# Two mixture-of-experts layers around an attention on 8 cores: b1 in its own transfer, first x tiles pair by pair, chunk 1 and the first gating one unit earlier

## The chip, the cores and the metric

One Trainium2 chip, all 8 cores of it. Every core runs the same program on its own rows; there is no exchange between cores. The time is that of the device, in microseconds, for the slowest core; the median of two runs before is 102.81 us.

## The reference

The input is `x`, (2, 1024, 128) in f32. Three steps, each with its residual; LayerNorm has no scale or shift.

```python
x = x + 0.5 * ffn(layernorm(x), w1, b1, w2, b2, wr, br)
x = x + attn(layernorm(x), W)
x = x + 0.5 * ffn(layernorm(x), w1, b1, w2, b2, wr, br)

def ffn(x, ...):                        # E = 4 experts, K = 2 are taken, H = 512, D = 128
    logits = x @ wr + br
    vals, idx = top_k(logits, 2); gates = softmax(vals)
    h = gelu(einsum('nd,edh->enh', x, w1) + b1)      # exact gelu, every expert for every row
    y = einsum('enh,ehd->end', h, w2) + b2
    c = einsum('eh,ehd->ed', gelu(b1), w2) + b2
    return sum_k gates_k * (y[idx_k] - c[idx_k] + c.sum(0))

def attn(x, W):                         # softmax over all 1024 rows of the batch
    probs = softmax(x @ x.T / sqrt(128))
    kept = where(probs < 0.01, 0, probs); vac = sum of the probs under 0.01
    return (kept / (kept.sum() + 1e-9)) @ x + 0.01 * (vac broadcast over D) @ W.T
```

## The kernel before

Each core has the 1024 rows of one batch as eight tiles of 128 rows and owns the first two. The attention needs all eight after the first layer, so every core computes the first layer for all of them, the attention and the second layer for its own two.

**Engines.** TensorE (PE) does all products and transposes; SyncE (SP) and ScalarE (ACT) issue the transfers; ScalarE does gelu, tanh and exp and copies; VectorE (DVE) does norms, splits, router and gatings; GpSimd (POOL) does the powers of -0.5 (`rstd`, L783), weight splits (L765, L770), the sums of gelu(b1) * w2 (`b1_tile_sum`, L754 to L760) and some adds (L778). Each engine works through one list, written out by hand, in order; an instruction that waits for a semaphore holds everything behind it on its engine.

**First layer.** The first layer's matmuls take f32 data as two fp32r parts, hi and lo, and multiply three of the four pairs (L364, L367, L370 in `up`; L439 to L441 in `down`); some units, the "direct" ones, use plain f32 in `down` (L436). The rows are two chunks of four tiles. A unit is one 512-column piece of hidden values; there are 32 (`FFN1_UNITS`), in the order `ORDER` at the top, units 0 to 3 for expert 0 of chunk 0, 4 to 7 for expert 1, 8 to 15 for chunk 1, and so on. For unit u:

- TensorE `up(u)` writes `h_ps[u % 4]`; the first use of chunk 1's transposed rows is up(8);
- ScalarE `gelu(u)` (L622 for the hi part, L626);
- VectorE `split(u)` (L919, lo part; for a few units also L917, hi part);
- TensorE `down(u)` adds into one of three banks `y_ps`, one for each "share" of four units;
- VectorE `gate(share)` (L933) multiplies the share by its gates and frees the bank. down(12), the first of the fourth share, waits for gate(0). gate(0) needs also `constant_columns` (L979 to L983), which need `b1_shares` (L497 on TensorE).

All engines run the same loop over u: TensorE does up(u+3) and then down(u), ScalarE gelu(u+3), VectorE split(u+3); everything else is hung in at given values of u. For a chunk: statistics (L824, L829, L833), `rstd`, `normalise` (L839), transposes `x_T` (L452), `x_hi` (L607 on ScalarE), `x_lo` (L848 on VectorE), `router_logits` (L464, L465), `router_rank` (L867 to L878), `router_choice` (L885 to L895), `tanh` (L655 on ScalarE), `router_gates` (L902, L906), then on SyncE a store of the gates to DRAM (L322) and a load that broadcasts them to all partitions (L325). x arrives in three parts: tiles 0 and 1 (part 0), 2 and 3 (part 1), 4 to 7 (part 2, chunk 1). ups 0 and 1 use part 0 only, up(2) is the first with part 1. `warm_up` (L540) is idle work for TensorE.

**Start.** ScalarE issues the two halves of the first w1 and then one transfer of all constants, 156 columns: b1 is the first 16, then b2, wr, br and W. It then waits for the constants, since its next instruction is the gelu of b1 (L691), with x_hi(0), w1_first_hi(0), x_hi(1), w1_first_hi(1), w1_split_hi(1), gelu(0) and gelu(1) behind it.

**After the loop.** `back` (L484) transposes the summed shares of chunk 0 at u == 26 and of chunk 1 at u == 30; then come the attention and the second layer on two tiles.

Of the kernel before, what the change touches and what calls it, by code (L numbers as in the profile page):

```python
# [17 lines left out]
LAG = 3  # L18
# [11 lines left out]
def build(nc, x, w1, w2, consts, out):  # L30
# [4 lines left out]
    K = E * HT  # L35
# [81 lines left out]
    with ExitStack() as ctx:  # L117
# [71 lines left out]
        consts_in = sem("consts_in")  # L189
# [153 lines left out]
        def _(pe):  # L343
# [199 lines left out]
            warm_up(12)  # L543
            pe.wait_ge(ident_done, 1)
            x_T(0)
            x_T(1)
            warm_up(4)
            for u in range(LAG):
                up(u)
            router_logits(0)  # L550

            for u in range(FFN1_UNITS):
                if u == 4:
                    x_T(OWN_PART - 1)
                if u + LAG < FFN1_UNITS:
                    up(u + LAG)
                if u == 6:
                    router_logits(1)
                if u == 10:
                    b1_shares()  # L560
                if u == 26:
                    back(BACK_FIRST, 0)
                if u == 30:
                    back(BACK_BASE, 1)
                down(u)
# [39 lines left out]
        def _(act):  # L605
# [79 lines left out]
            for half in range(2):  # L685
                cols = slice(half * H // 2, (half + 1) * H // 2)
                act.dma_start(w1_raw[:, 0, cols], w1[:, 0, cols]).then_inc(w1_first_in[half], 16)
            act.dma_start(const_in[:], consts).then_inc(consts_in, 16)
            load_gelu_table()
            act.wait_ge(consts_in, 16)  # L690
            nc.scalar.activation(gelu_b1[:], b1_col, ACT.Gelu).then_inc(gelu_b1_done, 1)  # L691
            x_hi(0)
            w1_first_hi(0)
            x_hi(1)
            w1_first_hi(1)
            w1_split_hi(1)
            gelu(0)
            gelu(1)
# [3 lines left out]
            for u in range(FFN1_UNITS):  # L702
                if u == 4:
                    x_hi(OWN_PART - 1)
                if u + LAG < FFN1_UNITS:
                    gelu(u + LAG)
                if u == 0:
                    w2_split_hi(1)
                    tanh(0)
                if u == 5:  # L710
                    w1_split_hi(2)
                if u == 8:
                    tanh(1)
                if u == 9:
                    w2_split_hi(2)
# [29 lines left out]
        def _(pool):  # L745
# [52 lines left out]
            w1_split_lo(1)  # L798
            w2_split_lo(0)
            rstd(ffn_norm, 3, *X_PARTS[2])  # L800
# [18 lines left out]
        def _(dve):  # L819
# [225 lines left out]
            for part in range(2):  # L1045
                dve.wait_ge(x_in[part], 16)
                norm_stats(ffn_norm, *X_PARTS[part])
                norm_var(ffn_norm, part + 1, *X_PARTS[part], X_PARTS[part][0])
            for part in range(2):
                normalise(ffn_norm, ffn_normed, part + 1, *X_PARTS[part])  # L1050
# [4 lines left out]
            w1_first_lo(0)  # L1055
            x_lo(0)
            x_lo(1)
            w1_first_lo(1)
            dve.wait_ge(x_in[2], 16)
            norm_stats(ffn_norm, *X_PARTS[2])  # L1060
            norm_var(ffn_norm, 3, *X_PARTS[2], X_PARTS[2][0])
            dve.wait_ge(before_done, E - 1)
            router_rank(0)
            router_choice(0)
            normalise(ffn_norm, ffn_normed, 3, *X_PARTS[2])

            for u in range(FFN1_UNITS):
                if u == 5:
                    x_lo(OWN_PART - 1)
                if u == 11:  # L1070
                    constant_columns()
                    gate(0)
# [15 lines left out]
                if u == 0:  # L1088
                    router_gates(0)
                if u == 7:  # L1090
                    router_rank(1)
                if u == 8:
                    router_choice(1)
                if u == 10:
                    router_gates(1)
# [95 lines left out]
```

## Time and profile before

| | us |
|---|---|
| median of two runs (102.08 and 103.53) | 102.81 |
| profiled execution, its own time | 102.29 |
| span of its slowest core (core 3) | 100.5 |
| spans of the others | 99.1 to 100.2 |
| PE busy | 89.2 (89%) |
| PEld busy | 74.1 (74%) |
| DVE busy | 63.1 (63%) |
| ACT busy | 56.2 (56%) |
| POOL busy | 31.4 (31%) |

A share of busy time is a mean over stages. PE is TensorE's matmuls, PEld its weight loads beside them; matmuls overlap, so the time between two starts (0.23 us for 512 columns of fp32r at full clock) says more than the length of one. A name such as L439 is a line of the kernel; L607 is one helper for all of ScalarE's copies. An arrow in brackets names what ended an engine's idle time. The granted clock is 1.00 at 2.4 GHz and 0.50 at 1.2 GHz.

### The profile page before, as it was taken

What the parts mean: (1) busy time and instruction counts of PE and PEld (TensorE: products, weight loads), DVE (VectorE), ACT (ScalarE), POOL (GpSimd) and SP (SyncE); (2) the same over time, 40 slices, a digit from 0 to 9 for tenths busy, and PEclk for the clock granted to TensorE, in tenths of its full rate; (3) what the DMA queues carried; (4) which work ended last, traced back from release to release, by engine and by line L of the source; (5) the groups of instructions that cost most, each with busy time, mean ns of one, the idle gap of its engine ahead of it and who ended that gap; (6) DMA issues with size and microseconds to landing.
All of it is one profiled execution on the core that took longest, in us unless ns stands there. A gap on an engine that the chain in (4) does not pass through costs nothing.

```text
span 100.5 us, 1539 instructions; the slowest of 8 cores (99.1 to 100.5 us)
## 1 busy us (share of the span) xinstructions
PE 89.2 (89%) x500; PEld 74.1 (74%) x500; DVE 63.1 (63%) x189; ACT 56.2 (56%) x122; POOL 31.4 (31%) x45
## 2 busy tenths in 40 slices
PE   4964999989999972999999998997987989999990
PEld 3733699867768842778877787996555969999990
DVE  1216666998228359858989793999629963530231
ACT  1400769097965593437686774512975497684500
POOL 4022057999980050364154113452300022000000
PEclk9999589999999999579999999999999999999999
DMA  0878950000570000650000000000000000000001
GB/s 24 123 129 180 393 226 0 0 0 3 121 307 0 0 3 3 173 245 0 0 0 0 7 0 0 0 3 0 0 0 10 0 0 0 0 0 7 0 0 52
DMA packets 2744, 5.05 MB, mean 50 GB/s; under 512 B 560, under 2 KB 1456, under 8 KB 2480
## 3 DMA queue, kind: packets, MB, share of 16 engines
q1 hardware_dynamic: 2160, 4.54, 15.7%
q10 hardware_dynamic: 576, 0.41, 1.5%
q8 instruction: 4, 0.07, 0.3%
q14 instruction: 4, 0.03, 0.1%
HBM read 4.80 MB, written 0.15 MB: 49 GB/s over the span
## 4 chain that ended last, share of the span: by engine, by line
PE 65%; DVE 15%; DMA 6%; ACT 6%; issue 4%; POOL 2%; SPq 0%; DVEq 0%
PE y_ps L402 11%; PE h_ps L367 7%; PE h_ps L370 7%; PE h_ps L364 7%; DMA X<-x 6%; PE y_ps L439 4%; PE y_ps L441 4%; PE y_ps L440 4%; PE h_ps L384 3%; PE h_ps L516 3%; DVE ffn_normed L839 2%; PE y_ps L533 2%; PE prep_ps L533 2%; PE h_ps L523 2%; ACT h_ps L626 2%
## 5 line engine op out<-in xcount | busy, mean ns | idle before, releaser
L919 DVE TENSOR_TENSOR h_lo<-h_ps,h_hi 128x512 fp32r<-128x512 f32 x22 | 15.0, 689 | 8.6 <-ACT h_ps L626 8.4
L622 ACT ACTIVATE h_hi<-h_ps,const_in 128x512 fp32r<-128x512 f32 x17 | 11.7, 689 | 8.6 <-PE h_ps L370 8.6
L364 PE MATMUL h_ps<-xT_hi,w_hi 128*128 128x512 f32 (+1 forms) x40 | 16.1, 403 | 0.0
L626 ACT ACTIVATE h_full<-h_ps,const_in 128x256 f32<-128x256 f32 (+1 forms) x28 | 12.2, 492 | 6.4 <-PE h_ps L370 6.4
L626 ACT ACTIVATE h_ps<-h_ps,const_in 128x512 f32<-128x512 f32 x22 | 14.4, 660 | 1.8 <-PE h_ps L370 1.8
L367 PE MATMUL h_ps<-xT_hi,w_lo 128*128 128x512 f32 (+1 forms) x40 | 14.9, 373 | 0.0
L370 PE MATMUL h_ps<-xT_lo,w_hi 128*128 128x512 f32 (+1 forms) x40 | 14.8, 370 | 0.0
L402 PE MATMUL y_ps<-w_raw,h_full 128*128 128x128 f32 x96 | 12.2, 275 | 0.0
L402 PEld LDWEIGHTS y_ps<-w_raw,h_full 128*128 128x128 f32 x96 | 11.4, 192 | 0.0
L439 PE MATMUL y_ps<-h_hi,w_lo 128*128 128x512 f32 x22 | 9.2, 419 | 2.5 <-DVE y_sum L933 2.5
L778 POOL TENSOR_TENSOR y_sum<-y_sum,y_gated 128x512 f32<-128x512 f32 x5 | 6.4, 1283 | 14.4 <-DVE y_gated L933 14.3
L364 PEld LDWEIGHTS h_ps<-xT_hi,w_hi 128*128 128x128 f32 x40 | 8.1, 203 | 2.2 <-ACT xT_hi L607 0.6
L367 PEld LDWEIGHTS h_ps<-xT_hi,w_lo 128*128 128x128 f32 x40 | 7.9, 199 | 1.7 <-issue 0.5
L370 PEld LDWEIGHTS h_ps<-xT_lo,w_hi 128*128 128x128 f32 x40 | 8.0, 201 | 1.3 <-DVE xT_lo L848 0.2
L440 PE MATMUL y_ps<-h_lo,w_hi 128*128 128x512 f32 x22 | 8.9, 406 | 0.0
L441 PE MATMUL y_ps<-h_hi,w_hi 128*128 128x512 f32 x22 | 8.9, 406 | 0.0
L783 POOL TENSOR_TENSOR ffn_rstd<-ffn_var_eps,neg_half 128x2 f32<-128x2 f32 (+2 forms) x5 | 3.6, 712 | 16.6 <-DVE ffn_var_eps L833 16.6
L540 PE MATMUL h_ps<-warm 128*128 128x512 f32 x16 | 7.2, 628 | 1.5 <-DVE warm L1044 1.5
L960 DVE SCALAR_TENSOR_TENSOR X<-y_ps,row_gates,X 128x128 f32<-128x128 f32 x12 | 3.8, 347 | 7.1 <-PE y_ps L402 6.9
L770 POOL TENSOR_TENSOR w_lo<-w_raw,w_hi 128x512 fp32r<-128x512 f32 x4 | 5.2, 1288 | 8.6 <-ACT w_hi L607 7.2
L439 PEld LDWEIGHTS y_ps<-h_hi,w_lo 128*128 128x128 f32 x22 | 4.4, 201 | 3.9 <-DVE y_sum L933 2.9
L540 PEld LDWEIGHTS h_ps<-warm 128*128 128x128 f32 x16 | 4.9, 317 | 2.6 <-DVE warm L1044 1.5
(141 smaller groups left out, 170.1 us busy)
## 6 DMA issues: line engine op xcount, KB each, us to landing
gate_all<-gate_dram SPq DMA_DIRECT2D x2, 1024.0 KB, 5.8
w_raw<-w SPq DMA_DIRECT2D x7, 256.0 KB, 7.2
X<-x SPq DMA_DIRECT2D x2, 128.0 KB, 4.8
w_raw<-w ACTq DMA_DIRECT2D x2, 128.0 KB, 5.1
X<-x SPq DMA_DIRECT2D x1, 256.0 KB, 9.2
const_in<-consts ACTq DMA_DIRECT2D x1, 78.0 KB, 8.9
y<-X ACTq DMA_DIRECT2D x1, 64.0 KB, 1.6
y<-X SPq DMA_DIRECT2D x1, 64.0 KB, 1.6
```

Source lines behind the costliest of these rows:

```text
L364: mm(ps, hi, hi_x, start=True, stop=False)
L367: mm(ps, lo, hi_x, start=False, stop=False)
L370: last = mm(ps, hi, lo_x, start=False, stop=True)
L402: last = mm(rows_ps(share, t), h_full[:, u % NBUF, i * n + t * P:i * n + (t + 1) * P], w2_raw[:, k, :], start=False, stop=(k % HT == HT - ...
L439: mm(ps, w2_lo[:, k, :], hi, start=start, stop=False)
L440: mm(ps, w2_hi[:, k, :], lo, start=False, stop=False)
L441: last = mm(ps, w2_hi[:, k, :], hi, start=False, stop=stop)
L540: mm(h_ps[:, NBUF - 1, :], warm[:, 0:P], warm[:], start=True, stop=True)
L622: nc.scalar.activation(h_hi[:, b, cols], h_ps[:, b, cols], ACT.Gelu, bias=b1_col[:, k:k + 1])
L626: last = nc.scalar.activation(full[:, b, cols], h_ps[:, b, cols], ACT.Gelu, bias=b1_col[:, k:k + 1])
L778: gp.tensor_tensor(y_sum[:, C, :], y_sum[:, C, :], y_gated[:, a % 2, :], ALU.add).then_inc(y_sum_done, 1)
L919: ve.tensor_tensor(h_lo[:, b, :], h_ps[:, b, :], h_hi[:, b, :], ALU.subtract).then_inc(h_lo_done, 1)
```

## The change

- The constants come in two transfers: the 16 columns of b1 between the two halves of the first w1, the other 140 behind them. The gelu of b1 moves behind gelu(1); gelu(0) is now the first to wait for b1.
- The x pairs go through one after the other: on VectorE the second pair's statistics stand behind the first pair's normalise; on TensorE up(0) and up(1) stand ahead of x_T(1), with 11 and 2 warm-up matmuls in place of 12 and 4; on ScalarE w1_first_hi(0) stands ahead of x_hi(0), and w1_split_hi(1) between gelu(0) and gelu(1).
- GpSimd does rstd of part 2 ahead of w2_split_lo(0), VectorE normalises part 2 ahead of router_rank(0), and the split of wr stands behind x_lo(1).
- In the loop, these stand one unit earlier: x_T(2), router_logits(1) and b1_shares on TensorE, x_hi(2) on ScalarE, x_lo(2), router_rank(1), router_choice(1), router_gates(1), constant_columns and gate(0) on VectorE. tanh(1) stays at u == 8, gate(1) at u == 12.

```diff
--- before.py
+++ after.py
@@ -186,7 +186,7 @@
         x_in = [sem(f"x_in{part}") for part in range(OWN_PART)]
         w1_first_in = [sem(f"w1_first_in{half}") for half in range(2)]
         w1_in, w2_in = [sem(f"w1_in{e}") for e in range(E)], [sem(f"w2_in{e}") for e in range(E)]
-        consts_in = sem("consts_in")
+        b1_in, consts_in = sem("b1_in"), sem("consts_in")
         gate_out, gate_in = [sem(f"gate_out{C}") for C in range(NCH)], [sem(f"gate_in{C}") for C in range(NCH)]
         out_done = [sem(f"out_done{t}") for t in range(OT)]
         zeroed, ident_done, before_done, ones_done, warm_zero = (
@@ -540,23 +540,24 @@
                     mm(h_ps[:, NBUF - 1, :], warm[:, 0:P], warm[:], start=True, stop=True)
 
             pe.wait_ge(warm_zero, 1)
-            warm_up(12)
+            warm_up(11)
             pe.wait_ge(ident_done, 1)
             x_T(0)
+            warm_up(2)
+            up(0)
+            up(1)
             x_T(1)
-            warm_up(4)
-            for u in range(LAG):
-                up(u)
+            up(2)
             router_logits(0)
 
             for u in range(FFN1_UNITS):
-                if u == 4:
+                if u == 3:
                     x_T(OWN_PART - 1)
                 if u + LAG < FFN1_UNITS:
                     up(u + LAG)
-                if u == 6:
+                if u == 5:
                     router_logits(1)
-                if u == 10:
+                if u == 9:
                     b1_shares()
                 if u == 26:
                     back(BACK_FIRST, 0)
@@ -682,25 +683,30 @@
                 first, end = PIECES[q][i]
                 copy(keptT[:, q, first:end], piece_ps(q, i)).then_inc(keptT_done, 1)
 
-            for half in range(2):
+            def load_w1_first(half):
+
                 cols = slice(half * H // 2, (half + 1) * H // 2)
                 act.dma_start(w1_raw[:, 0, cols], w1[:, 0, cols]).then_inc(w1_first_in[half], 16)
-            act.dma_start(const_in[:], consts).then_inc(consts_in, 16)
+
+            load_w1_first(0)
+            act.dma_start(b1_col, consts[:, 0:K]).then_inc(b1_in, 16)
+            load_w1_first(1)
+            act.dma_start(const_in[:, K:], consts[:, K:]).then_inc(consts_in, 16)
             load_gelu_table()
-            act.wait_ge(consts_in, 16)
+            w1_first_hi(0)
+            x_hi(0)
+            w1_first_hi(1)
+            x_hi(1)
+            act.wait_ge(b1_in, 16)
+            gelu(0)
+            w1_split_hi(1)
+            gelu(1)
             nc.scalar.activation(gelu_b1[:], b1_col, ACT.Gelu).then_inc(gelu_b1_done, 1)
-            x_hi(0)
-            w1_first_hi(0)
-            x_hi(1)
-            w1_first_hi(1)
-            w1_split_hi(1)
-            gelu(0)
-            gelu(1)
             w2_split_hi(0)
             gelu(2)
 
             for u in range(FFN1_UNITS):
-                if u == 4:
+                if u == 3:
                     x_hi(OWN_PART - 1)
                 if u + LAG < FFN1_UNITS:
                     gelu(u + LAG)
@@ -796,8 +802,8 @@
             rstd(ffn_norm, 1, *X_PARTS[0])
             rstd(ffn_norm, 2, *X_PARTS[1])
             w1_split_lo(1)
+            rstd(ffn_norm, 3, *X_PARTS[2])
             w2_split_lo(0)
-            rstd(ffn_norm, 3, *X_PARTS[2])
             w2_split_lo(1)
             for e in range(E):
                 b1_tile_sum(e)
@@ -1042,32 +1048,34 @@
                 norm_var(ffn_norm, OWN_PART + q + 1, q, 1, NT + q)
 
             ve.memset(warm[:].bitcast(F32), 0.0).then_inc(warm_zero, 1)
-            for part in range(2):
+            def part_stats(part):
+
                 dve.wait_ge(x_in[part], 16)
                 norm_stats(ffn_norm, *X_PARTS[part])
                 norm_var(ffn_norm, part + 1, *X_PARTS[part], X_PARTS[part][0])
-            for part in range(2):
-                normalise(ffn_norm, ffn_normed, part + 1, *X_PARTS[part])
+
+            part_stats(0)
+            w1_first_lo(0)
+            normalise(ffn_norm, ffn_normed, 1, *X_PARTS[0])
+            part_stats(1)
+            x_lo(0)
+            normalise(ffn_norm, ffn_normed, 2, *X_PARTS[1])
+            w1_first_lo(1)
+            x_lo(1)
             dve.wait_ge(consts_in, 16)
             ve.tensor_copy(wr_parts[:, 0:E], wr_raw).then_inc(wr_hi_done, 1)
             dve.wait_ge(wr_hi_done, 1)
             ve.tensor_tensor(wr_parts[:, E:2 * E], wr_raw, wr_parts[:, 0:E], ALU.subtract).then_inc(wr_done, 1)
-            w1_first_lo(0)
-            x_lo(0)
-            x_lo(1)
-            w1_first_lo(1)
-            dve.wait_ge(x_in[2], 16)
-            norm_stats(ffn_norm, *X_PARTS[2])
-            norm_var(ffn_norm, 3, *X_PARTS[2], X_PARTS[2][0])
+            part_stats(2)
             dve.wait_ge(before_done, E - 1)
+            normalise(ffn_norm, ffn_normed, 3, *X_PARTS[2])
             router_rank(0)
             router_choice(0)
-            normalise(ffn_norm, ffn_normed, 3, *X_PARTS[2])
 
             for u in range(FFN1_UNITS):
-                if u == 5:
+                if u == 4:
                     x_lo(OWN_PART - 1)
-                if u == 11:
+                if u == 10:
                     constant_columns()
                     gate(0)
                 if u == 12:
@@ -1087,11 +1095,11 @@
                     split(u + LAG)
                 if u == 0:
                     router_gates(0)
+                if u == 6:
+                    router_rank(1)
                 if u == 7:
-                    router_rank(1)
-                if u == 8:
                     router_choice(1)
-                if u == 10:
+                if u == 9:
                     router_gates(1)
                 if u == 13:
                     w1_round(3)
```

## Rows read from the trace of the kernel before

**Rows 1.** Cores: span and mean granted clock.

```profile
core 0: 99.2 us, clock 0.983
...
core 3: 100.5 us, clock 0.966
```

**Rows 2.** Waits of TensorE, core 3: total us, times, longest.

```profile
PE y_ps L439 <- DVE y_sum L933: 2.5, 1, 2.5
PE prep_ps L452 <- DVE ffn_normed L839: 2.2, 2, 1.7
```

**Rows 3.** Windows, core 3: PE, PEld, DVE, ACT, POOL busy, clock, DMA.

```profile
10.00:12.00 2.00, 2.00 (x6) 1.13 (x5) 0.96 (x4) 1.45 (x6) 0.00 (x0) 0.50 1.06 396
...
42.00:44.00 2.00, 2.00 (x7) 1.52 (x6) 1.45 (x3) 0.91 (x2) 1.18 (x1) 0.50 1.01 418
...
46.00:57.00 11.00, 11.00 (x49) 8.84 (x48) 9.77 (x15) 8.55 (x15) 3.89 (x3) 1.00 0.00 0
```

**Rows 4.** Chain that ended last, core 3 and then core 0: start, us.

```profile
38.42 1.08 DVE y_sum L933
...
61.34 0.66 PE prep_ps L484 x4
...
38.52 1.07 DVE y_sum L933
...
59.90 0.66 PE prep_ps L484 x4
```

**Rows 5.** Timeline of VectorE, 15.7 to 23 us, core 3.

```profile
16.20 0.78 DVE L872 TENSOR_TENSOR greater<-logits 128x64 f32<-128x64 f32 x1
16.90 0.23 DVE L874 TENSOR_TENSOR equal<-logits 128x64 f32<-128x64 f32 x1
...
17.94 1.27 DVE L889 TENSOR_SCALAR taken<-rank 128x16 f32<-128x16 f32 x1
...
19.32 0.17 DVE L893 TENSOR_REDUCE taken_sum<-taken_logits 128x4 f32<-128x16 f32 x1
19.53 0.70 DVE L895 SCALAR_TENSOR_TENSOR tanh_in<-taken_sum,logits 128x16 f32<-128x16 f32 x1
20.15 2.55 DVE L839 TENSOR_SCALAR ffn_normed<-X,ffn_mean_var,ffn_rstd 128x128 f32<-128x128 f32 x4
```

**Rows 6.** Timeline of GpSimd, 15 to 22 us, core 3.

```profile
15.61 1.28 POOL L770 TENSOR_TENSOR w_lo<-w_raw,w_hi 128x512 fp32r<-128x512 f32 x1 [1.38 <-ACT w_hi L607]
16.85 1.01 POOL L783 TENSOR_TENSOR ffn_rstd<-ffn_var_eps,neg_half 128x4 f32<-128x4 f32 x1
...
19.14 1.05 POOL L754 TENSOR_TENSOR b_prod<-w_raw,gelu_b 128x512 f32<-128x512 f32 x1
...
21.16 0.46 POOL L760 TENSOR_TENSOR b_sum<-b_pair 128x128 f32<-128x128 f32 x1
21.57 1.04 POOL L754 TENSOR_TENSOR b_prod<-w_raw,gelu_b 128x512 f32<-128x512 f32 x1
```

**Rows 7.** Timeline of ScalarE, 20 to 24 us, core 3.

```profile
20.26 0.21 ACT L655 ACTIVATE tanh_out<-tanh_in 128x16 f32<-128x16 f32 x1 [2.43 <-DVE tanh_in L895]
...
23.23 0.62 ACT L607 ACTIVATE xT_hi<-prep_ps 128x512 fp32r<-128x512 f32 x1
```

**Rows 8.** Timeline of TensorE at up(8)'s third matmul, core 3.

```profile
24.77 0.45 PE L370 MATMUL h_ps<-xT_lo,w_hi 128*128 128x512 f32 x1
```

**Rows 9.** Timelines of the start: core 3 VectorE and ScalarE, core 0 VectorE.

```profile
7.21 0.49 DVE L824 BATCH_NORM_STATS2 ffn_stats<-X 128x6 f32<-128x128 f32 x2 [2.03 <-DMA X<-x]
...
10.55 0.22 ACT L691 ACTIVATE gelu_b<-const_in 128x16 f32<-128x16 f32 x1 [6.91 <-DMA const_in<-consts]
...
6.78 0.49 DVE L824 BATCH_NORM_STATS2 ffn_stats<-X 128x6 f32<-128x128 f32 x2 [5.38 <-DMA X<-x]
```

**Rows 10.** DMA issues of 21 to 45 us: queue, count, KB, us to landing.

```profile
gate_all<-gate_dram SPq DMA_DIRECT2D x2, 1024.0 KB, 5.8
gate_dram<-gates SPq DMA_DIRECT2D x2, 8.0 KB, 1.4
```

## The prediction

> **What bounds the kernel now.** I read the table of cores first [rows 1]: every core does the same work, ends lie between 99.1 and 100.5 us, and core 3 is the slowest. The profiled execution took 102.29 us, so 1.8 us lie around its span of 100.5; the two runs shown are 102.08 and 103.53, median 102.81, half a microsecond above it. I sum against 102.29. Then the waits of TensorE [rows 2]: it is the busiest engine (89.2 of 100.5 us), and up to the attention it has just two kinds of hole that this change touches, 2.5 us in front of L439 for `y_sum` (down(12), which needs gate(0)) and 2.2 us for `ffn_normed` (1.7 before x_T(0), 0.4 at the last tile of x_T(2)). Third, the windows with their granted clock [rows 3]: after the hole, which ends at 39.5, core 3 runs at 0.50 in 42:44, that is 1.2 instead of 2.4 GHz. Fourth, the chain of two cores between the same two points, gate(0) and the first back-transpose L484 [rows 4]: 22.9 us on core 3, 21.4 us on core 0, which had the same hole but kept its clock. So the hole costs 2.5 us, and the slow clock behind it 1.5 us more where it falls. Behind L484 both need 39.2 us, and nothing of the change lies there.
>
> What sets gate(0)? VectorE does everything in order, and ScalarE too: tanh(1) waits for router_choice(1), gelu(12) stands behind tanh(1), split(13) behind gelu(13), and gate(0) behind split(13).
>
> The same pattern stands in front of the first gating: tanh(0) holds ScalarE until VectorE has `tanh_in` at 20.23 [rows 5, 7], gelu(4) to gelu(6) follow, and the third matmul of up(8) (the first that reads chunk 1's `xT_lo`) comes at 24.7 [rows 8].
>
> **Part 1, b1 alone and the x pairs one by one.** Before, ScalarE sat 6.9 us for the constants until 10.55 [rows 9] with everything behind it. b1 is 8 KB; the nearest row is the store of the gates, also 8 KB, landed 1.4 us after issue [rows 10]. Bounds: 1.4 us, and the 8.9 us that the whole of consts took (6.91 us of waiting from 3.6 us on, [rows 9]). Even the upper end lands before gelu(0) is due at 12, so the term is 0; one more issue of 0.45 us on ScalarE's queue delays the second w1 half and lies under the table load. The Trainium skill (DMA: Bandwidth & Descriptors, Rules for kernel authors) says to coalesce small transfers, since under 64 KB one pays mostly overhead; by it the extra transfer would be a loss of its own, by rows 10 it is hidden either way.
>
> The new queue on core 3: x pair 1 lands at 7.2 [rows 9]; statistics 0.95, x_lo(0) 0.4, rstd and normalise(1) 1.0, w1_first_lo(1) 0.4, so the second w1 half is ready at 10.1. up(1) waits for it, and x_T(1) now stands behind up(1) on TensorE: 1.1 us of up(1) at the half clock of 10:12 [rows 3], 0.6 transpose, 0.4 x_hi, 0.4 x_lo: 12.5. Then wr_parts 0.4 and part_stats(2), whose last operation waits for GpSimd's w1_split_lo(1): 14.8. rstd(3) takes 1.01 [rows 6] and is done at 15.9 instead of 17.86. The first ups and the logits end near 14.5 instead of 15.5. So the start gains 1 us on TensorE. On core 0, whose first pair lands only at 6.8 [rows 9], the pairs in series give 1.5 us back: rstd(3) ends at 17.4.
>
> **Part 2, normalise(2) ahead of router_rank(0).** This is where I expect the loss. Rows 5 beside rows 6 show two engines taking turns: `greater` starts at 16.20 and ends at 16.98 as GpSimd's w2 subtraction ends at 16.89; `taken` (16 elements) takes 1.27 us, until the next subtraction makes room for the product at 19.14; `tanh_in` 0.70, until b_prod ends at 20.19; four normalises take 2.55 us beside the pair, the sum and the next product, though they have only 128 columns each. Beside rstd (`equal`, 0.23 us) and in a reduction (`taken_sum`, 0.17) nothing is held. So each long GpSimd operation lets one short VectorE operation through, two where GpSimd itself pauses 0.08 us between dependent steps.
>
> Before, only three operations ahead of tanh(0) were held, since three of them fell beside rstd. Now rstd(3) comes first, the normalises start with it done at 15.9, exactly when w2_split_lo(0) starts, and w2_split_lo(1) and the twelve b1 operations (product, pair, sum for each expert) follow without a hole (they end at 17.2, 18.5, 19.7, 20.6, 21.1, 22.2, 23.1, 23.6 by the durations of rows 6, the pair's being what lies between product and sum). Eleven operations must go through: the normalises end near 19.9, router_rank(0)'s two logits 20.35, `greater` and `equal` 20.7, the product 21.2, the addition 22.3, `taken` and `taken_logits` 23.1, `tanh_in` 23.7 to 24.7; I take 24.2, **4.0 us later** than 20.23. Lower end: no hold at all, 15.9 and sixteen operations of 0.2 to 0.23 us, the rows that nothing held: 19.1 to 19.6, a gain of 1. Upper end: strictly one for one, 26.0. I stay near the upper end because the work beside which these operations now fall is that of the held rows.
>
> The Trainium skill (GPSIMD Engine Reference, Specifications) says that GpSimd's SBUF interfaces are shared with VectorE, with contention for two-port modes or two SBUF inputs. By it `equal`, with two SBUF inputs beside rstd, would be held as well; the row says 0.23 us, free. Taken strictly it would give the 26.0, as the first rival below.
>
> **Part 3, chunk 1 one unit earlier.** x_T(2) at u == 3 puts x_hi(2), 0.6 us [rows 7], ahead of gelu(6): before, the third matmul of up(8) came 4.5 us after `tanh_in` (20.23 to 24.7); now tanh 0.15, gelu(4) 1.25, gelu(5) 0.6, x_hi 0.6, gelu(6) 1.25, split(6) 0.7, x_lo(2) 0.65 make 5.3: **+0.8 us**. TensorE, ready for down(4) at 22, stands idle for some 4.5 us and again before up(8). The clock fell after less than that on cores 0 and 3; a fall costs up to the 1.5 us of rows 4, some of it spent while idle: between 0 and 1.5, I take **+1.2 us**.
>
> **Part 4, router(1) and gate(0) earlier.** From down(4), TensorE is dense at 1.4 us a unit: down(12) is due 13.2 us later. New VectorE order: split(9) ends at +6.0, rank 7.0, split(10) 7.6, choice 8.8, tanh(1) at once (1.8 us of ScalarE's wait gone), gelu(12) 10.2, split(12) 10.9, gates and constant columns 11.9, gate(0) 1.08: 13.0, before 13.2. split(13) follows at 13.7 and is due at 14.6. **-2.5 us**, and **-1.5 us** of slow clock where there was one. The b1 shares move up too; their four sums, 2.4 us each from 19.1 on [rows 6], end near 28.7, before they are due at 31. The gates' broadcast takes 1.4 us for the store [rows 10] and 5.8 for the load [rows 10]: chunk 0's lands some 7.3 us after router_gates(0), near 32, ahead of a gate(0) at 40 in this shifted time, and chunk 1's is a unit earlier than it was. VectorE is 0.7 us further behind afterwards; in 46:57 it is busy 9.8 of 11 us [rows 3], so 1.2 us of room: 0.
>
> **Sum.** Core 3: +4.0 + 0.8 + 1.2 - 2.5 - 1.5 = +2.0, 102.5. Core 0 begins from 99.2, pays 1.5 more at the start and had no slow clock to win back: 5.5 + 0.8 + 1.2 - 2.5 = +5.0, 104.2. Whether some core has such a late first pair changes from run to run; I take 102.7 for the slowest, with 1.8 outside **104.5 us**. Its own range is 103.0 to 106.0.
>
> **Rivals.**
> (a) *Strict turns* (slower side): one VectorE operation per GpSimd operation, `tanh_in` at 26.0, 1.8 later, 106.3 us. It decides once more than six of the router's operations are held. For it: `taken`; against it: `equal` and the passes at 20.2. Chance 0.08.
> (b) *A hole in GpSimd's stream*: w2_split_lo(1) needs w2_hi(1), which ScalarE gives about 16.9, only 0.3 us before GpSimd wants it at 17.2. If it is later, the normalises run free, `tanh_in` comes near 21, and 3.2 us of the 4.0 go, with a part of the clock's 1.2: 100.5 us. For it: the small margin, and the 1.38 us that GpSimd idled before w2_split_lo(0) [rows 6]. Chance 0.17.
> (c) *The turns hardly matter* (faster side): the rows' holds are due to the few places where they fell; chain 1 us early, no new hole, gate(0) in time: -1.0 + 0.8 - 2.5 - 1.5 = -4.2, 98.1 us. For it: the start and part 4, which stand on rows; against it: every long GpSimd row of rows 6 has a held VectorE row beside it. Chance 0.25.
> The forecast has 0.5, half of it beyond 2%.
>
> About 2% of 102.8 is what a measurement can tell from no change, so the borders are 100.75 and 104.9. Faster: 0.25 + half of (b), 0.34. Slower: 0.25 + 0.08 = 0.33. Within: 0.33. No sign has most of the chance. The range reaches from (c) to beyond the forecast's own: 98.0 to 106.0.
>
> **What would show it.** Right: `tanh_in` L895 first ending after 23, normalises one per GpSimd row, ScalarE waiting over 5 us before L655, TensorE idle over 3 us before the first L439 with a clock of 0.5 behind it, and no 2.5 us wait of L439 for `y_sum` later. Wrong: `tanh_in` before 21.5, which makes it (b) or (c); a wait for `y_sum` of over 1 us, which makes part 4 wrong; rstd(3) beside idle VectorE or after 18, which makes part 1 wrong.

## The result, and the profile after

The changed kernel takes **107.18 us** median (105.96 to 108.24) where the kernel before, measured beside it, takes 102.85 (101.74 to 103.72): ratio 1.045, 95% interval 1.038 to 1.051. It is slower by some 4.5 us; forecast were 104.5 and a range up to 106.0. Ratios leave out executions in which the cores of one die ran slower than those of the other, medians hold them; where too few others are left, the median stands without a ratio. A time after "beside" is the kernel before in the same session. 1% is 1.03 us.

The table of cores of the changed kernel; its execution took 105.96 us. It answers to [rows 1]:

```profile
core 1: 101.1 us, clock 0.966
core 2: 104.2 us, clock 0.967
core 3: 101.9 us, clock 0.983
...
core 5: 104.1 us, clock 0.934
```

Before, the cores ended within 1.4 us of each other; now they spread over 3.1 us, and two kinds are slow. Core 2 first. VectorE's timeline (start us, duration us, engine, line, operation, shapes, count, and in brackets the idle time before it with its releaser), answering to [rows 5]:

```profile
16.05 4.27 DVE L845 TENSOR_SCALAR ffn_normed<-X,ffn_mean_var,ffn_rstd 128x128 f32<-128x128 f32 x4 [1.20 <-POOL ffn_rstd L789]
20.24 0.16 DVE L873 TENSOR_TENSOR logits_lo<-prep_ps,const_in 128x16 f32<-128x16 f32 x1
...
20.79 1.06 DVE L880 TENSOR_TENSOR equal<-logits 128x64 f32<-128x64 f32 x1
21.88 0.77 DVE L884 TENSOR_TENSOR equal<-equal,before 128x64 f32<-128x64 f32 x1
22.69 0.51 DVE L891 TENSOR_TENSOR greater<-greater,equal 128x64 f32<-128x64 f32 x1
...
23.48 0.66 DVE L895 TENSOR_SCALAR taken<-rank 128x16 f32<-128x16 f32 x1
...
24.46 0.49 DVE L901 SCALAR_TENSOR_TENSOR tanh_in<-taken_sum,logits 128x16 f32<-128x16 f32 x1
```

GpSimd on the same core, answering to [rows 6]:

```profile
15.90 2.53 POOL L776 TENSOR_TENSOR w_lo<-w_raw,w_hi 128x512 fp32r<-128x512 f32 x2
18.38 1.05 POOL L760 TENSOR_TENSOR b_prod<-w_raw,gelu_b 128x512 f32<-128x512 f32 x1
19.51 0.72 POOL L764 TENSOR_TENSOR b_pair<-b_prod 128x256 f32<-128x256 f32 x1
...
20.73 1.04 POOL L760 TENSOR_TENSOR b_prod<-w_raw,gelu_b 128x512 f32<-128x512 f32 x1
```

Set the two side by side: the four normalises end at 20.3, as the pair of 19.51 does, and `equal` at 21.85, as the product of 20.73 does. `tanh_in` ends at 24.95; before it was 20.23, and ScalarE waits 8.2 us for it. TensorE's timeline on core 2, holes only:

```profile
27.19 0.47 PE L439 MATMUL y_ps<-h_hi,w_lo 128*128 128x512 f32 x1 [3.61 <-DVE h_lo L925]
29.92 0.80 PE L370 MATMUL h_ps<-xT_lo,w_hi 128*128 128x512 f32 x1 [0.55 <-DVE xT_lo L854]
...
44.79 0.50 PE L439 MATMUL y_ps<-h_hi,w_lo 128*128 128x512 f32 x1 [0.38 <-DVE y_sum L939]
```

The hole of 3.61 us at down(4) is there, the third matmul of up(8) comes 4.97 us after `tanh_in`, and the hole for `y_sum` [rows 2] has shrunk to 0.38. Windows of core 2 (columns as in [rows 3]):

```profile
24.00:27.20 3.20, 0.01 (x1) 0.04 (x1) 1.82 (x6) 2.22 (x5) 2.96 (x5) 1.00 0.03 3
27.20:30.00 2.80, 2.25 (x6) 1.30 (x6) 1.29 (x2) 1.95 (x4) 0.51 (x2) 0.56 0.39 120
30.00:34.30 4.30, 4.30 (x12) 3.14 (x13) 0.69 (x1) 1.78 (x3) 1.26 (x1) 0.50 0.42 170
```

Behind the hole the clock is at 0.50, 1.2 GHz, until 34.3, where it was at 1.00 while TensorE stood still. Core 5 loses first in another place, the start. ScalarE's and TensorE's timelines there, and its windows:

```profile
6.82 0.38 ACT L608 ACTIVATE xT_hi<-prep_ps 128x256 fp32r<-128x256 f32 x1 [2.40 <-PE prep_ps L452]
11.12 0.42 ACT L608 ACTIVATE w_hi<-w_raw 128x256 fp32r<-128x256 f32 x1 [3.91 <-DMA w_raw<-w]
```

```profile
11.58 0.58 PE L364 MATMUL h_ps<-xT_hi,w_hi 128*128 128x256 f32 x1 [1.97 <-ACT w_hi L608]
```

```profile
8.00:16.00 8.00, 4.69 (x20) 3.91 (x20) 3.41 (x19) 2.47 (x7) 1.05 (x2) 0.62 0.76 260
16.00:20.30 4.30, 4.30 (x20) 4.03 (x18) 3.03 (x9) 2.88 (x8) 3.18 (x3) 0.52 0.00 0
```

ScalarE waits 3.91 us for the second half of w1's first tile, TensorE behind it 1.97, and it runs at half clock for some 10 us up to 20.1. Four of the eight cores, 0, 4, 5 and 6, have over 10 us of half clock there; on 0, 4 and 6 it is the first half of w1, which stands ahead of b1, for which ScalarE waits, 2.5 to 2.9 us.

### The profile page after: what moved, and what is told of

It reads as the page before. It is cut to its first block, busy times and chain, and to the rows that moved or that the text cites. A ratio compares the mean times of both kernels' runs of the same rounds, so it can differ in the third digit from the quotient of the medians.

```text
span 104.2 us, 1535 instructions; the slowest of 8 cores (101.1 to 104.2 us)
## 1 busy us (share of the span) xinstructions
PE 89.7 (86%) x497; PEld 73.2 (70%) x497; DVE 66.5 (64%) x189; ACT 56.6 (54%) x122; POOL 31.4 (30%) x45
## 3 DMA queue, kind: packets, MB, share of 16 engines
q1 hardware_dynamic: 2160, 4.54, 12.9%
## 4 chain that ended last, share of the span: by engine, by line
PE 53%; DVE 21%; ACT 9%; DMA 8%; issue 3%; POOL 2%; ACTq 1%; DVEq 0%
PE y_ps L402 10%; DMA w_raw<-w 8%; PE h_ps L370 5%; PE h_ps L367 5%; PE h_ps L364 5%; DVE ffn_normed L845 4%; PE y_ps L439 3%; PE y_ps L440 3%; PE y_ps L441 3%; PE h_ps L384 3%; PE h_ps L516 3%; ACT h_ps L627 2%; DVE h_lo L925 2%; PE y_ps L533 2%; ACT h_hi L623 2%
## 5 line engine op out<-in xcount | busy, mean ns | idle before, releaser
L364 PE MATMUL h_ps<-xT_hi,w_hi 128*128 128x512 f32 (+1 forms) x40 | 16.6, 414 | 0.7 <-ACT xT_hi L608 0.5
L367 PE MATMUL h_ps<-xT_hi,w_lo 128*128 128x512 f32 (+1 forms) x40 | 14.4, 360 | 0.1
L789 POOL TENSOR_TENSOR ffn_rstd<-ffn_var_eps,neg_half 128x2 f32<-128x2 f32 (+2 forms) x5 | 3.5, 708 | 17.3 <-DVE ffn_var_eps L839 17.2
L845 DVE TENSOR_SCALAR ffn_normed<-X,ffn_mean_var,ffn_rstd 128x128 f32<-128x128 f32 x10 | 6.2, 656 | 2.7 <-POOL ffn_rstd L789 2.7
L436 PE MATMUL y_ps<-h_full,w_raw 128*128 128x256 f32 (+1 forms) x20 | 7.1, 473 | 0.0
```

The costliest lines, as they stand in the source:

```text
L364: mm(ps, hi, hi_x, start=True, stop=False)
L367: mm(ps, lo, hi_x, start=False, stop=False)
L436: last = mm(ps, w2_raw[:, k, :], h_full[:, b, cols], start=start, stop=stop)
L845: ve.tensor_scalar(dst[:, t, :], X[:, t, :], norm.mean_var[:, t, 0:1], norm.rstd[:, t:t + 1], ALU.subtract, ALU.mult).then_inc(norm.y_done, 1)
```

## The experiments

Theory: the loss is the taking of turns behind normalise(2), which makes `tanh_in` late, then a hole, then the half clock. Rivals: part 4 itself, the order alone, or the start. First each part alone, and GpSimd's b1 sums held back.

**Part 4 alone**, on the kernel before (likewise `b1_shares()` at 9, `router_rank(1)` at 6, `router_choice(1)` at 7, `router_gates(1)` at 9):

```diff
-                if u == 6:
+                if u == 5:
                     router_logits(1)
...
-                if u == 11:
+                if u == 10:
                     constant_columns()
```

> The kernel before with part 4 alone: the second chunk's logits, choice and gates, the b1 shares and the first gating one unit earlier; start and order of normalise(2) as before. My theory (the loss comes from the turns of VectorE and GpSimd behind normalise(2), with TensorE's hole and its half clock): part 4 by itself is a gain, the 2.5 us wait of TensorE for the first gating goes and its half clock with it, 98.8 to 100.5 us, 2.5 to 4 us under the kernel before. Rival (part 4 itself hurts, as VectorE falls behind in the units after it): 103 us or more. Rival (the gating gets a new wait of the same size): 102.3 to 103.3.

99.44 us, ratio **0.966** (0.958 to 0.974). TensorE's timeline on the slowest core, 1:

```profile
39.05 0.50 PE L439 MATMUL y_ps<-h_hi,w_lo 128*128 128x512 f32 x1 [1.00 <-DVE y_sum L933]
```

The wait is 1.0 us at most instead of 2.5, and no core has a half clock after 24 us. Part 4 is a gain, and the first rival falls.

**Parts 2 and 3 alone**, on the kernel before (likewise `x_hi` and `x_lo`, and `rstd` ahead of `w2_split_lo(0)`):

```diff
+            normalise(ffn_norm, ffn_normed, 3, *X_PARTS[2])
             router_rank(0)
             router_choice(0)
-            normalise(ffn_norm, ffn_normed, 3, *X_PARTS[2])
...
-                if u == 4:
+                if u == 3:
                     x_T(OWN_PART - 1)
```

> The kernel before with parts 2 and 3 alone: normalise(2) ahead of the first router rank, x_T(2), x_hi(2) and x_lo(2) one unit earlier. My theory: tanh_in ends some 4.5 us later than the 20.23 of before, TensorE idles about 3.6 us at down(4), its clock halves, and the wait for the first gating stays: +5 to +7, 107.8 to 110 us. Rival (the series in the start is what hurts): within 1 us of the kernel before, 102 to 104 us, with tanh_in at 21 or earlier.

107.09 us, ratio 1.031 (1.020 to 1.041). TensorE on core 0, the slowest:

```profile
23.65 0.47 PE L439 MATMUL y_ps<-h_hi,w_lo 128*128 128x512 f32 x1 [2.50 <-DVE h_lo L919]
...
43.59 0.50 PE L439 MATMUL y_ps<-h_hi,w_lo 128*128 128x512 f32 x1 [2.46 <-DVE y_sum L933]
```

Two holes. The cores end between 99.8 and 104.6: not every core has the first one. `tanh_in` begins at 18.8 to 22.0, less late than I expected, and the time is under my 107.8 to 110, so something of the changed kernel's 23.3 to 24.5 comes from elsewhere.

**The start alone**, the changed kernel with parts 2, 3 and 4 taken back:

> The changed kernel with parts 2, 3 and 4 undone: b1 in its own small transfer and the x pairs one by one through norm, split and the first ups, all else as before. My theory: the start is worth between -1 and +1.5 us, 101.8 to 104.3 us, and the wait for the first gating is there as before. Rival (late first up(1) and a longer half clock at the start are the loss): 105 us or more, with TensorE's half clock over 6 us at the start.

103.39 us (103.06 to 104.72) beside 102.42: about 1 us slower, within my range. **Start and part 4**, the changed kernel with parts 2 and 3 taken back:

> The changed kernel with parts 2 and 3 undone: the start in series and part 4. If the parts add, it is the sum of the start alone (103.4, +1.0) and part 4 alone (99.4, -3.0): 100.4, between 99.8 and 101. Rival (start and part 4 disturb each other, which would account for the 2 us by which the whole change is slower than the sum of its parts): 102 or more.

101.53 us (100.2 to 102.36) beside 103.18, between my range and the rival's. Part 4 alone was 3.0 under its kernel before, this is 1.6 under: the start costs over 1 us here too. **Parts 2, 3 and 4** with the old start:

> The kernel before with parts 2, 3 and 4, that is the changed kernel with the old start. If the parts add: the kernel before plus 4.7 (parts 2 and 3 alone) less 3.0 (part 4 alone), 104.1, between 103 and 105. Rival (behind the late tanh_in part 4 gains less, since the gating is then late as well): 105.5 to 107. The changed kernel, measured beside it, less this one is what the start costs within the change.

104.50 us (102.78 to 109.59) beside 103.18, that is 1.3% more. Part 4 gives back less here than alone: from 1.031 to 1.013 by the medians, 1.8% instead of 3.4%. The changed kernel is some 3 us worse. Cores 0 and 4 of its profiled execution end at 97.2 and 101.0. VectorE on core 0, where GpSimd idles from 14.0 to 15.9 and from 17.2 to 18.6:

```profile
14.12 1.11 DVE L839 TENSOR_SCALAR ffn_normed<-X,ffn_mean_var,ffn_rstd 128x128 f32<-128x128 f32 x4 [1.20 <-POOL ffn_rstd L783]
...
17.24 0.21 DVE L874 TENSOR_TENSOR equal<-logits 128x64 f32<-128x64 f32 x1
```

and on core 4, where it works from 16.59 without a hole:

```profile
14.55 1.98 DVE L839 TENSOR_SCALAR ffn_normed<-X,ffn_mean_var,ffn_rstd 128x128 f32<-128x128 f32 x4 [1.20 <-POOL ffn_rstd L783]
...
17.87 1.07 DVE L874 TENSOR_TENSOR equal<-logits 128x64 f32<-128x64 f32 x1
```

The same code has `tanh_in` at 18.75 on the one and 21.56 on the other. On all eight cores GpSimd waits 0.9 to 1.4 us for w2_hi(1) ahead of its second w2 subtraction, which is the hole of my rival (b); how much it spares differs from core to core, and the slowest of eight sets the time.

**GpSimd's b1 sums held**, in the changed kernel:

```diff
+            pool.wait_ge(router, ROUTER_OPS - 1)
             for e in range(E):
                 b1_tile_sum(e)
```

> The changed kernel, but GpSimd starts its b1 products and sums only once tanh_in of the first chunk is there (it waits for the router's operation before the tanh), so that VectorE's router operations run without them. My theory: equal, product, add and taken of the first router take .25 to .75 each again, tanh_in comes 0.8 to 1.2 us earlier, and the whole is 1 to 3 us under the changed kernel, 104.2 to 106.2 us. Rival (the order alone decides, not the taking of turns): tanh_in no earlier than 0.3 us and no change, 106.7 to 107.7. Rival (the b1 sums come late and hold the b1 shares): 108 us or more.

102.61 us, ratio **1.000** (0.995 to 1.006): 4.4% of the time goes by one wait on an engine off the path, more than I expected. `tanh_in` begins 2.4 us earlier in the mean of the eight cores (19.7 to 22.6), where I expected 0.8 to 1.2; 0.6 of it is that the normalises begin earlier. **The same hold** with part 4 alone, and with parts 2 to 4 in the old start:

> The kernel before with part 4 and with GpSimd's b1 products and sums held until the first chunk's taken_sum is there. If the turns of the two engines cost in the old order too: equal and taken of the first router at .25 us each, tanh_in 0.8 to 2 us earlier than in the kernel before, and 97.5 to 99 us, up to 2 us under part 4 alone (99.4). Rival (in the old order nothing waits for tanh_in closely enough, and the b1 sums only come later): 99.0 to 100.2, as part 4 alone. Rival (sums late, b1 shares late): 101 or more.

100.19 us, ratio 0.971 (0.957 to 0.986), as part 4 alone and not the 97.5 to 99 of my theory: in the old order the hold is worth nothing.

> The kernel before with parts 2, 3 and 4 (old start), and with the b1 products and sums of GpSimd held until the first chunk's taken_sum is there. The runs so far: parts 2 to 4 without the hold 104.5, with a mean core span of 99.2 but a slowest of 103.4, and on its slow cores 4 and 7 (4: tanh_in 21.56) the router's operations run beside GpSimd's b1 product at 1.08, 1.07 and .78 us where core 0 has .51, .21 and .23. My theory (whether a core loses depends on whether GpSimd works while VectorE does the normalise and the router): the hold takes the slow cores away, equal and greater at .5 us or less on all, slowest core 98 to 100, 100 to 102 us. Rival (the order of normalise and router itself makes the slow cores): 103.5 or more, the slowest core still 3 us over the mean.

100.87 us (without the hold 104.5); the cores end between 96.4 and 99.1. The hold matters only where normalise(2) stands ahead of the router.

**TensorE kept busy in the hole:**

```diff
+                if u == 4:
+                    for _ in range(12):
+                        mm(y_ps[:, 2, :], warm[:, 0:P], warm[:], start=True, stop=True)
```

> The changed kernel with twelve more matmuls on zeros ahead of down(4), which fill TensorE's hole (3.61 us on core 2) while it waits for the first chunk's h_lo; nothing else is changed. It prices the clock fall behind the hole by itself. My theory (the hole's idle time is followed by a half clock that costs about 3 us where it lasts 6.8 us and 1.7 us where it lasts 3.4): 1 to 3 us under the changed kernel, 104.2 to 106.2 us, and no half clock between 24 and 44 us on core 2. Rival (what costs is the hole alone and the clock would fall anyway, or the cores that end last lose their time in the start): within 0.7 us of the changed kernel, 106.5 to 107.9.

106.01 us, ratio 1.019 (1.002 to 1.036), against 1.045 without: 1.2 us by the medians, 2.7 by the ratios, with an interval of nearly 2 us to either side. Seven of the eight cores of its profile have no half clock between 24 and 44 us; the late `tanh_in` (22.8 to 25.7) remains. So the clock behind the hole is a part of the loss, and this run alone does not show how large a one.

**What costs in the start?** The first idea was the place of the second chunk's statistics:

```diff
             normalise(ffn_norm, ffn_normed, 2, *X_PARTS[1])
+            part_stats(2)
             w1_first_lo(1)
...
-            part_stats(2)
             dve.wait_ge(before_done, E - 1)
```

> The changed kernel with the second chunk's statistics taken ahead of w1_first_lo(1) and x_lo(1) in VectorE's stream instead of behind them. In the changed kernel VectorE waits 2.37 us for xT_hi ahead of x_lo(1) (core 0) with the statistics behind it, rstd(3) starts at 15.8, with the old start at 13.0 (parts 2 to 4 alone). If that place is what makes the start cost some 3 us within the whole change: tanh_in 1.5 to 3 us earlier, 103.5 to 105.5 us. Rival (the start costs by its late second half of w1, which holds up(1)): tanh_in no earlier, 106.5 to 107.9. Rival (the statistics now delay x_lo(1) by their 1.7 us and up(1) with it): 108 or more.

107.51 us, `tanh_in` at 22.9 to 26.0, not earlier: no gain, that idea fell, and its first rival's figure came. The other was the place of b1's transfer, tried with start and part 4:

```diff
             load_w1_first(0)
-            act.dma_start(b1_col, consts[:, 0:K]).then_inc(b1_in, 16)
             load_w1_first(1)
+            act.dma_start(b1_col, consts[:, 0:K]).then_inc(b1_in, 16)
```

> Start and part 4 (101.5), with b1's small transfer issued behind both halves of w1's first tile instead of between them. With it between, ScalarE waits 2.97 and 3.67 us for the second half on cores 3 and 5 (w_hi at 11.4 and 11.0), TensorE 2.2 and 2.3 us for w_hi, and their clock is at half for 10.2 us; cores 4 and 6 wait little and end at 97.1 and 95.3. If b1's place makes the half late: w_hi of the second half 1 us or more earlier on such cores, half clock of at most 6.8 us, and 99.5 to 100.7 us. Rival (the half is late because all eight cores load at once, wherever b1 stands, and the series makes TensorE wait for it): 101 to 102 us, with waits of 2 us for w_hi on some cores as before.

**99.21 us** (98.26 to 100.75), the fastest median of all. ScalarE on core 5:

```profile
7.12 0.38 ACT L608 ACTIVATE xT_hi<-prep_ps 128x256 fp32r<-128x256 f32 x1 [1.56 <-PE prep_ps L452]
7.60 0.42 ACT L608 ACTIVATE w_hi<-w_raw 128x256 fp32r<-128x256 f32 x1
```

With b1 between the halves this `w_hi` began on core 5 at 11.02, after 3.67 us of waiting. Mean over eight cores: 8.1 us here, 10.0 with b1 between. The windows of core 5, here and with b1 between:

```profile
6.00:16.00 10.00, 9.04 (x52) 7.12 (x51) 7.58 (x32) 5.77 (x15) 4.46 (x5) 1.00 0.59 210
```

```profile
6.00:16.00 10.00, 6.67 (x28) 5.05 (x27) 3.92 (x20) 2.95 (x8) 1.14 (x2) 0.71 0.81 231
```

52 matmuls at full clock instead of 28 at 0.71. The same kernel a second time:

> The series in the start with b1's transfer behind both halves of w1, and part 4; parts 2 and 3 undone: once more, in more rounds, since the kernel before ran disturbed beside it the first time. If 99.2 was its undisturbed time: 98.3 to 99.6 us, ratio to the kernel before .955 to .967, that is 0.2 to 1 us under part 4 alone. Rival (that chip was simply quicker for it): 99.8 to 101.

100.35 us beside 104.08, ratio **0.964** (0.958 to 0.971): the ratio is in my range, the time in the rival's. It beats both kernels, but not part 4 alone (0.966): with part 4 and nothing else, the series in the start is worth nothing that can be measured. **b1 between the halves in the old start**, with part 4:

```diff
                 act.dma_start(w1_raw[:, 0, cols], w1[:, 0, cols]).then_inc(w1_first_in[half], 16)
+                if half == 0:
+                    act.dma_start(b1_col, consts[:, 0:K]).then_inc(consts_in, 16)
-            act.dma_start(const_in[:], consts).then_inc(consts_in, 16)
+            act.dma_start(const_in[:, K:], consts[:, K:]).then_inc(consts_in, 16)
```

ScalarE and VectorE wait for both transfers there (`wait_ge(consts_in, 32)`).

> The kernel before with part 4 and b1 in its own small transfer between the halves of w1's first tile, the start's order as before. There ScalarE takes w_hi only behind the constants (9.3 to 11.7 us), so the second half has slack that the series doesn't have. If the small transfer itself is what delays the loads: 100.3 to 102 us, 1 to 2.5 over part 4 alone. Rival (it only hurts where the series makes TensorE wait for the second half): 99.0 to 100.2, as part 4 alone (99.4).

101.67 us, ratio 0.982 (0.973 to 0.990), 1.6% over part 4 alone: the small transfer hurts without the series too. Here it is the constants that hold ScalarE: the second half of w1 lands at 9.5 us instead of 7.8, the constants at 10.6 instead of 9.4, and ScalarE begins at 10.7 instead of 9.5 (means of eight cores). Whether b1 behind both halves would cost as much in the old start was not tried. **The changed kernel with b1 behind the halves**, and with the hold as well:

> The changed kernel with b1's small transfer issued behind both halves of w1's first tile; one line is moved. If its place is the larger part of the loss: w_hi of the second half at 8 to 9 us instead of 8.9 to 11.1, little half clock before 24 us, and 103.5 to 105.5 us (2 to 3.5 under the changed kernel, as start and part 4 gained 2.3). Rival (the late tanh_in is a loss of its own and covers the start's, since both lie ahead of down(4)): 106 to 107.5, with tanh_in still at 23.5 to 24.5. Rival (an earlier start moves the router onto GpSimd's w2 splits and b1 sums even more): as the changed kernel or slower.

106.87 us, ratio 1.030 (1.020 to 1.040), over my range; the first rival's figure came. The second half of w1 is taken up early, as I expected, but on five of the eight cores GpSimd now has no hole and the four normalises take 4.26 us (two cores in the changed kernel, none in parts 2 to 4 with the old start). The last rival of this expectation is thus right in part: the earlier start moves the router onto GpSimd's work. Together with parts 2 to 4 the series costs some 1.7% (1.013 by the medians to 1.030), though with part 4 alone it costs nothing.

> The changed kernel with b1's transfer behind both halves and with GpSimd's b1 sums held until taken_sum. If place of b1 and turns are the two causes and add: the held kernel (102.6) less 2 to 2.5, 100 to 101 us; what is left over the 99.2 of start and part 4 is what normalise(2) ahead of the router costs by its order. Rival (the order alone costs nothing once both are mended): 98.7 to 99.7. Rival (the two causes are one: either cures both): 102 to 103.

104.34 us beside 104.08 by the medians, with a lowest of 101.46; ratio **0.981** (0.971 to 0.991), which on 102.85 is 100.9 us. By the ratio the place of b1 and the turns add, as I expected. These two are the cleanest pair, for on core 0 both take normalise(2) up at the same time. Without the hold: VectorE, TensorE, windows.

```profile
15.31 4.26 DVE L845 TENSOR_SCALAR ffn_normed<-X,ffn_mean_var,ffn_rstd 128x128 f32<-128x128 f32 x4 [1.20 <-POOL ffn_rstd L789]
...
20.04 1.06 DVE L880 TENSOR_TENSOR equal<-logits 128x64 f32<-128x64 f32 x1
...
23.70 0.49 DVE L901 SCALAR_TENSOR_TENSOR tanh_in<-taken_sum,logits 128x16 f32<-128x16 f32 x1
```

```profile
26.44 0.77 PE L439 MATMUL y_ps<-h_hi,w_lo 128*128 128x512 f32 x1 [3.60 <-DVE h_lo L925]
29.17 0.80 PE L370 MATMUL h_ps<-xT_lo,w_hi 128*128 128x512 f32 x1 [0.26 <-DVE xT_lo L854]
```

```profile
28.00:38.00 10.00, 9.74 (x30) 6.62 (x29) 3.68 (x10) 4.72 (x9) 1.27 (x1) 0.64 0.33 101
```

With the hold:

```profile
15.23 2.98 DVE L846 TENSOR_SCALAR ffn_normed<-X,ffn_mean_var,ffn_rstd 128x128 f32<-128x128 f32 x4 [1.20 <-POOL ffn_rstd L789]
...
18.68 0.22 DVE L881 TENSOR_TENSOR equal<-logits 128x64 f32<-128x64 f32 x1
...
20.20 0.17 DVE L902 SCALAR_TENSOR_TENSOR tanh_in<-taken_sum,logits 128x16 f32<-128x16 f32 x1
```

```profile
22.62 0.47 PE L439 MATMUL y_ps<-h_hi,w_lo 128*128 128x512 f32 x1 [1.15 <-DVE h_lo L926]
25.35 0.50 PE L370 MATMUL h_ps<-xT_lo,w_hi 128*128 128x512 f32 x1 [1.34 <-DVE xT_lo L855]
```

```profile
28.00:38.00 10.00, 9.71 (x45) 7.38 (x43) 7.09 (x21) 7.65 (x14) 4.32 (x5) 1.00 0.08 15
```

`tanh_in` ends at 24.19 against 20.37, 3.8 us apart; up(8)'s third matmul 29.17 against 25.35, the same 3.8; the spans 103.8 against 97.7, 6.1. The 2.3 us between is what came behind that matmul, where the one core ran at half clock and the other did not.

## Why the prediction missed, step by step

Steps from the kernel before to the changed one, each between two measured ratios. The ratios have intervals of 0.6 to 1% to either side, so a step has one of some 1 to 1.5 us, and those of 1.7 and 1.5 us are barely clear of it. The order counts too: by the medians part 4 is worth 1.8% with parts 2 and 3 in place, and the series costs 1.7%.

| step | ratio from, to | us | my term |
|---|---|---|---|
| part 4 | 1, 0.966 | -3.5 | -4.0 |
| series in the start, b1 behind the halves | 0.966, 0.964 | -0.2 | 0 |
| parts 2 and 3, without the b1 sums beside them | 0.964, 0.981 | +1.7 | |
| the b1 sums beside them | 0.981, 1.030 | +5.0 | +6.0 with the row above |
| b1 between the halves | 1.030, 1.045 | +1.5 | 0 |

- **Part 1 failed: the term 0 for b1's transfer.** I asked when b1 itself is due, and took 1.4 us to landing from the store of the gates [rows 10]. In the changed kernel the 8 KB took 6.4 us to landing (mean of eight cores), which still harms nobody. The harm is to the transfer queued behind it: the second half of w1, issued at 1.66 instead of 1.2 us, lands at 9.6 us instead of 7.8 and is taken up at 9.9 instead of 8.3 (changed kernel, b1 between and behind). I had written that this delay lies under the table load. It is worth 1.5 to 2 us in four settings: 1.030 to 1.045, 0.981 to 1.000, 0.966 to 0.982 and, with start and part 4, 0.964 to 101.53 beside 103.18. Each of them alone is near its interval; that all four agree makes it clear. The Trainium skill (DMA: Bandwidth & Descriptors, Rules for kernel authors), which I cited, says to coalesce small transfers because of their overhead. By it there would be a loss, and I set it aside for a row of a quiet stretch; a loss came, but of the place and not of the small transfer by itself, as the same 8 KB behind both halves cost nothing (0.966 to 0.964). One of my own signs against this part came as well: VectorE stands idle for 1.20 us beside rstd(3), since the normalises now wait for it.
- **Part 2 held, a little short.** `tanh_in` was put at 24.2 and ended at 24.95 on core 2, with a row held for nearly every GpSimd row. On core 0 it ended at 23.96 by another way, a later start and shorter normalises, so that figure is near mine by luck. The experiments with the hold show the cause. What I had not seen is how its two halves divide: 1.7 us for the order, 5.0 for the work beside it, each with the clock that falls behind it.
- **Part 3 held in size:** 4.97 us instead of 5.3 from `tanh_in` to the third matmul (my terms add to 5.2), and 4.54 before. TensorE's hole at down(4) was 3.6 us, not 4.5. Its clock term of 1.2 (0 to 1.5) was too small: the half clock lasted 6.8 us on core 2, and 2.3 us is the price in the last pair of core 0, where it lasted 10.2. I wrote there that the clock fell on cores 0 and 3; after the hole for `y_sum` it fell on core 3 and core 0 kept it, as I had read beside [rows 4] myself. From the third matmul to the first L484, core 2 took 35.1 us and core 0, at full clock by then, 33.0.
- **Part 4 held:** 3.5 us against 4.0 by itself; a wait of up to 1.0 us is left. In the changed kernel I expected gate(0) done 13.0 us after down(4); it is done 17.6 after it on core 2 and still holds TensorE for just 0.38, since TensorE had slowed as well.
- **The sum.** The misses, 1.5 for b1, 0.7 for parts 2 and 3, 0.5 for part 4 and -0.2 for the series, make 2.5; I had taken 0.2 over core 3's sum, which leaves 2.3 of the 2.7 us between 104.5 and 107.2, and the rest is that I summed from an execution of 102.29, half a microsecond under the median of 102.85. Without the first it would have been at the edge of the range, 105.9 by the ratio 1.030, whose interval reaches to 107.0.
- **The rivals.** (b) did appear, on six of eight cores: GpSimd waits 1.23 us for w2_hi(1) on core 0 and the normalises take 1.98 us instead of 4.27. It saved nothing, as the start was later there and `equal` then took 1.30 beside the subtraction. (a) did not come, and (c) neither: with the sums held the changed kernel is at 102.6, not at 98.1. That cores differ, and that the slowest counts, I wrote of the late first pair alone and gave it no width: in the profile of parts 2 to 4 with the old start the mean span over cores is 98.2 us against 99.8 before, and the slowest core's 101.0 against 100.5. My sum for core 0 came to 104.2, what the two slowest cores of the changed kernel took; they took it for other reasons, and I used 102.7.

## What to carry to other kernels

Ask of a small transfer put ahead of a large one not when it lands but what the large one then costs, and ask it in the crowded stretch. Price an order on VectorE together with what GpSimd does meanwhile: one wait on GpSimd, an engine busy for a third of the time, gave back 4.4% of the whole. Count the time by the core that has every delay, not by the one that the profile happens to name. What a part is worth depends on the others: measure it with them and without.

## What the runs showed of the hardware

Four normalises of 128 columns took 1.11 us with GpSimd idle, 1.98 beside one subtraction of 512 columns, 2.98 beside two, and 4.27 beside two, a product and a pair: 0.6 to 1 us for each GpSimd operation that one of them meets. `equal`, which reads SBUF twice, was free beside `rstd` before, 0.23 us, and held beside the product, 1.06, and beside the subtraction, 1.30. The Trainium skill (GPSIMD Engine Reference, Specifications) tells of SBUF interfaces that the two engines share, with contention where VectorE runs in a 2-port mode or reads two SBUF inputs. `equal` beside product and subtraction agrees, and beside `rstd` it does not; the normalises have one large input each and were held, and no run shows in which mode they ran.

ScalarE's queue has the first half of w1, then the transfers of the start, and every core loads at the same time. There the place counted more than the size (means of eight cores): the third transfer landed at 9.0 to 9.9 us where it was the 128 KB half of w1 (seven runs), and at 9.0 to 9.7 where it was the 8 KB of b1 (four runs). The second landed at 6.7 to 7.6 us with 8 KB and at 7.5 to 8.0 with 128 KB. So 8 KB ahead of the half moved it by a whole place, 1.6 to 2.3 us in the four settings, though its issue moved by only 0.45. Why a place lasts so long stays open.

TensorE's clock at half lasted from 3.4 to 10.2 us on most cores, and it differed between cores of one execution that run the same code. What decides it stays open: holes of 2.5 to 3.6 us were followed by it on core 0 of parts 2 and 3 alone and on core 2 of the changed kernel, the hole of 2.47 us on core 5 of parts 2 and 3 was not, nor the one of 1.15 us on core 0 of the last pair, while on cores 1 and 2 of that run 3.4 us at half came behind holes of 1.14 and 1.15.
